# A four-block transformer on one core: biases as products, scores in four quadrants, values transposed in column tiles, new instruction orders

## The chip, the core and the metric

The kernel runs on one core of one Trainium2 chip. The metric is the device time of one execution in microseconds (us). A core has a matrix engine (TensorE, PE in the profile; its weight loads are listed apart as PEld), a vector engine (VectorE, DVE), a scalar engine (ScalarE, ACT), a general engine (GpSimd, POOL) and a sequencer that issues transfers (SyncE, SP). Each engine executes its own instructions in the order written, and they meet at semaphores.

## The reference, cut to what matters

The input x has 128 sequences of 64 tokens with 128 features, and so has the context. Four blocks are added to x one after the other, each on a layer norm of x:

```python
x = x + L0_xattn(ln(x), ctx)   # one head of 128 features, with biases bq, bk, bv
x = x + L0_ffn(ln(x))          # attention of 8 heads of 64 (no mask); for each head the best 2 of 5
                               # experts make its values, and the best 2 of 5 others its output
x = x + L1_xattn(ln(x), ctx, mask)   # 16 heads of 8, keys masked, biases bq, bk, bv, bo
x = x + L1_ffn(ln(x))          # bit_linear(silu(depthwise_conv(bit_linear(x, w1)) + conv_b), w2)
# bit_linear rounds each token's row to 8 bits by its largest value and the weights to -1, 0, 1
```

## The kernel before, in words

A tile is 128 tokens, two sequences, and there are 64 tiles. Names begin with the block: `a_` is the first attention, `b_` and `z_` the expert attention and its output, `c_` the attention of 16 heads, `d_` the quantised feed-forward. Each engine has a list of parts, such as `b_scores` on PE or `c_recips` on DVE, and each part of the steady loop stands there with a lag: `(4, c_values)` in pass k works on tile k - 4. So one pass of the loop, the period, takes every block one tile further, each on another tile. The loop covers the passes 8 to 61, 54 of them; before and after it come straight lists that fill and empty the pipeline (`fill`, `run`, `drain`). The order in the lists is written out by hand or by a planner outside, and nothing reorders it on the chip. Transfers are issued by SP from a list of the same kind.

The parts that matter here, with their lines:

- `d_turn` (L616) transposes the quantised row of the last block in PE, and `d_xt` (L398) on ACT copies it out three times. After `d_xt` ACT has 24 exponentials of 64 columns (`c_exps0`, `b_exp`, `c_exps1`, L455 and L470) and then `b_pt` (L462), which empties bank b1.
- `z_turn` (L734) writes that bank b1, so it waits for `b_pt`. Then come `z_down` (L741), whose result `z_end` (L1031, DVE) adds to x, and the layer norm statistics of it. One DVE instruction (`ln_vareps`, L937), one power on POOL (`ln_pow`, L327) and one more DVE instruction (`ln_negmean`, L943) serve the norms of three blocks at once; `b_norm` and `c_norm` (L504) on ACT then normalise.
- `b_turn`, `b_xt`, `b_gatevals` (L604, L390, L626) lead to the gates; ACT copies them (`b_gxs`, L409), DVE compares them (`b_compare`, L965) and goes on to `d_norm` ... `d_unscale` (L1084 to L1094), whose result `d_turn` of this pass needs.
- `c_values` (L747) multiplies the transposed probabilities of the 16 heads with the values. Each head's row sum comes as a ninth column. `c_recips` and `c_normalise` (L1044, L1048) divide, `c_turno` (L770) and `c_ot` (L500) transpose the result, and `c_down` (L774) projects it.
- `b_scores` (L665) has 16 products of 64 rows and 64 columns, which alternate between the two diagonal quarters of the array. Every 32-bit product is two matmul instructions in the trace.
- The bias of the convolution is a product of 3 rows (L658), the separation of the two sequences in the first attention one of 2 rows (L681), and the biases of the two attentions are added on POOL (`a_bias`, L333; `c_bias_add`, L354). The context is loaded twice (`load`, `load1`) and transposed twice (L624, L614).

## Time and profile before

| what | value |
|---|---|
| runs of the kernel before | 1304.34, 1305.44, 1305.7 us; median 1305.44 us |
| the profiled execution | 1305.55 us, its span 1303.8 us |
| PE busy | 1173.4 us, 90% |
| DVE busy | 1123.0 us, 86% |
| ACT busy | 1000.3 us, 77% |
| POOL busy | 731.3 us, 56% |
| granted PE clock, mean | 0.985 |

The span is from the first to the last instruction of the profiled execution, and 1.75 us of its time lie outside. Busy time counts an instruction from its start to its end; instructions of an engine overlap a little, so it is not the same as the time in which the engine could take nothing more.

### The profile page before, as it was taken

How to read it: one execution, taken by the hardware profiler on the slowest of the kernel's cores; microseconds unless marked ns; L12 is line 12 of the kernel's file. 1: busy time of each engine (PE TensorE's matmuls, PEld its weight loads, DVE VectorE, ACT ScalarE, POOL GpSimd, SP SyncE). 2: the span in 40 equal slices, each digit the busy share in tenths (PEclk: the TensorE clock that was granted, in tenths of full speed). 3: DMA queues.
4: the chain of work that ended last, by engine and by line, in shares of the span. 5: the costliest groups of instructions: out<-in, count | busy, mean ns of one | idle time of the engine just before them, and what ended most of it. 6: DMA issues, size and time to landing. Idle time of an engine off the chain costs nothing.

```text
span 1303.8 us, 36624 instructions
## 1 busy us (share of the span) xinstructions
PE 1173.4 (90%) x12884; PEld 868.2 (67%) x12884; DVE 1123.0 (86%) x3503; ACT 1000.3 (77%) x3586; POOL 731.3 (56%) x404
## 2 busy tenths in 40 slices
PE   4789999999999999999999999999999999999976
PEld 3566766766766676676676667667667676766652
DVE  4588998998889899889889989988988998998873
ACT  2478878788788888878878887787887888887762
POOL 2556556655655655665565565566556556556530
PEclk9899999999999999999999999999999999999996
DMA  3000000000000000000000000000000000000000
GB/s 85 16 8 18 10 17 16 8 16 16 8 16 16 12 12 16 16 8 16 16 10 14 16 16 9 16 16 8 16 16 8 16 16 14 10 16 14 8 6 7
DMA packets 45100, 19.73 MB, mean 15 GB/s; under 512 B 9541, under 2 KB 44679, under 8 KB 45066
## 3 DMA queue, kind: packets, MB, share of 16 engines
q1 hardware_dynamic: 44202, 19.03, 5.3%
q8 instruction: 19, 0.31, 0.1%
q10 hardware_dynamic: 864, 0.26, 0.1%
q14 instruction: 15, 0.12, 0.0%
HBM read 15.08 MB, written 4.19 MB: 15 GB/s over the span
## 4 chain that ended last, share of the span: by engine, by line
PE 50%; ACT 33%; DVE 7%; issue 5%; POOL 3%; SPq 0%; DMA 0%; DVEq 0%; POOLq 0%
PE bank L599 39%; ACT c_E L474 15%; PE bank L602 11%; ACT b_E L458 8%; ACT d_XP L383 3%; ACT b_PT L383 2%; POOL ln_r L330 2%; ACT b_O L383 1%; ACT b_xn L510 1%; DVE ln_mv L934 1%; ACT c_OT L383 1%; DVE b_cmp L970 1%; DVE ln_n L946 0%; DVE bank L1088 0%; DVE b_cmp L971 0%
## 5 line engine op out<-in xcount | busy, mean ns | idle before, releaser
L352 POOL TENSOR_TENSOR z_P<-b_O,b_cf 128x2560 f32<-128x2560 f32 x64 | 290.8, 4543 | 25.1 <-DVE b_cf L1027 25.1
L344 POOL TENSOR_TENSOR b_VP<-b_wv,b_GX 128x2560 f32<-128x2560 f32 x64 | 286.7, 4479 | 31.7 <-DVE b_wv L987 31.7
L336 POOL TENSOR_TENSOR a_xb<-xin,a_bv 128x128 f32<-128x128 f32 x64 | 29.1, 455 | 393.9 <-DVE x L962 393.9
L474 ACT ACTIVATE c_E<-bank,c_max 128x64 f32<-128x64 f32 x1024 | 233.6, 419 | 0.6 <-DVE c_max L998 0.6
L599 PE MATMUL bank<-W1K,d_XP 128*128 128x512 f32 x384 | 185.6, 620 | 0.0
L383 ACT ACTIVATE b_O<-bank 128x260 f32<-128x260 f32 x128 | 42.6, 384 | 135.0 <-PE bank L599 135.0
L599 PEld LDWEIGHTS bank<-W1K,d_XP 128*128 128x128 f32 x384 | 69.1, 193 | 78.1 <-issue 78.1
L458 ACT ACTIVATE b_E<-bank,b_max 128x64 f32<-128x64 f32 x512 | 116.7, 417 | 1.4 <-DVE b_max L993 1.2
L330 POOL TENSOR_TENSOR ln_r<-ln_v,halfneg 128x3 f32<-128x3 f32 x68 | 59.0, 868 | 83.9 <-DVE ln_v L941 80.0
L1005 DVE TENSOR_TENSOR z<-z_P 128x1280 f32<-128x1280 f32 x64 | 102.8, 1606 | 0.3 <-POOL z_P L352 0.3
L998 DVE TENSOR_REDUCE c_max<-bank 128x8 f32<-128x512 f32 x128 | 87.3, 684 | 10.6 <-PE bank L599 10.6
L383 ACT ACTIVATE c_PT<-bank 128x512 f32<-128x512 f32 x128 | 90.1, 706 | 0.4 <-PE bank L602 0.4
L970 DVE TENSOR_TENSOR b_cmp<-bank,b_GX 128x64 f32<-128x64 f32 (+3 forms) x256 | 55.8, 223 | 37.6 <-ACT b_GX L383 37.5
L1014 DVE TENSOR_TENSOR b_V<-b_VP 128x1024 f32<-128x1024 f32 x64 | 77.9, 1218 | 4.5 <-POOL b_VP L344 4.5
L602 PE MATMUL bank<-ident,c_E 128*128 128x128 f32 x512 | 77.0, 274 | 0.0
L383 ACT ACTIVATE d_XP<-bank 128x126 f32<-128x126 f32 (+1 forms) x192 | 39.2, 276 | 49.0 <-PE bank L602 49.0
L599 PE MATMUL bank<-b_K,b_Q 64*64 64x64 f32 x2048 | 73.5, 221 | 2.9 <-ACT b_Q L421 2.8
L599 PE MATMUL bank<-b_V,b_PT 64*64 64x65 f32 x2048 | 73.6, 220 | 0.6 <-DVE x L1033 0.6
L599 PE MATMUL bank<-c_V,c_PT 128*64 128x18 f32 x2048 | 71.3, 212 | 1.2 <-ACT c_PT L383 1.0
L599 PE MATMUL bank<-c_wo,c_OT 64*64 64x128 f32 x512 | 42.6, 280 | 32.6 <-ACT c_OT L383 32.5
L602 PE MATMUL bank<-ident,z_Z 128*128 128x128 f32 x192 | 34.7, 291 | 41.4 <-ACT b_PT L383 40.6
L599 PEld LDWEIGHTS bank<-b_K,b_Q 64*64 64x64 f32 x2048 | 64.8, 134 | 10.1 <-issue 3.9
(172 smaller groups left out, 3394.5 us busy)
## 6 DMA issues: line engine op xcount, KB each, us to landing
cin<-ctx_dram SPq DMA_DIRECT2D x128, 64.0 KB, 1.9
xin<-x_dram SPq DMA_DIRECT2D x64, 64.0 KB, 1.8
out_dram<-y SPq DMA_DIRECT2D x64, 64.0 KB, 1.6
mrow<-mask_dram SPq DMA_DIRECT2D x64, 4.1 KB
m_wk<-m_wk_dram SPq DMA_DIRECT2D x1, 256.0 KB, 2.9
...
```

What stands on the lines that cost most here:

```text
L330: sig(nc.gpsimd.tensor_tensor(ln_r[i][:, :], ln_v[:, :], halfneg[:, 0:1].broadcast_to([P, len(LN)]), ALU.pow), "ln_rstd")
L344: sig(nc.gpsimd.tensor_tensor(b_VP[:, :, :, :], g, v, ALU.mult), "b_VP")
L352: sig(nc.gpsimd.tensor_tensor(z_P[:, :, :, :], a, c, ALU.mult), "z_ZP")
L383: return sig(nc.scalar.activation(o, i_, ACT.Copy), name)
L458: last = nc.scalar.activation(b_E[:, g * SEQ:(g + 1) * SEQ], b0[:, g * SEQ:(g + 1) * SEQ], ACT.Exp, bias=b_max[:, g:g + 1])
L474: last = nc.scalar.activation(c_E[:, h, g % J4, g // J4, :], bk[:, g * SEQ:(g + 1) * SEQ], ACT.Exp, bias=c_max[:, h, g:g + 1])
L599: return nc.tensor.matmul(o, l, r, start=start, stop=stop)
L602: return nc.tensor.transpose(o, a, ident[:, :])
L970: v.tensor_tensor(b_cmp[:, :, 0:E - d, d - 1], raw[:, :, d:E], g[:, :, 0:E - d], ALU.is_gt)
L998: sig(v.tensor_reduce(c_max[:, b, :], bk[:, :].rearrange("p (j k) -> p j k", j=J1), AX, ALU.max, negate=True), f"c_max{b}")
L1005: sig(v.tensor_tensor(z_1[:, :, :, :], z_P[:, :, 0:4, :], z_P[:, :, 4:8, :], ALU.add), "z_1")
L1014: sig(v.tensor_tensor(b_V1[:, :, :, :], b_VP[:, :, 0:2, :], b_VP[:, :, 2:4, :], ALU.add), "b_V1")
```

## The change

- Biases as products: three new tiles hold a bias as three bf16 rows (`AB`, `OB`, and `CB` as before), padded with zeros to 128 rows, and `ones3` is their partner. The bias of the first attention's values is one more product in `a_proj`, the output bias of the 16-head attention one more in `c_down`; `a_bias` and `c_bias_add` on POOL are gone, and x for the residual is loaded a second time (`load2`). `batch_b` has 128 rows too.
- Scores in four quadrants: `b_scores` writes heads of j = 0, 1 to bank b0 and of j = 2, 3 to bank b1, with the output halves crossed, so that four consecutive products use four different quarters of the array. The maxima and the exponentials read both banks.
- 16-head values in column tiles: `c_values` has now the values as the stationary and the probabilities as the moving operand, in four tiles of 32 columns, and its result comes out transposed. Eight more products with `c_ones` write each head's sum to all of its rows, so `c_recips` takes the reciprocal of 128x128 elements instead of 128x16. `c_turno` and `c_ot` are gone.
- Context passed on by DMA: the transposed context of the first attention is copied to `ctxT` (`keep`) and from there to `c_CT` (`hand`), and the second load and the second transposition are gone.
- Gates: `b_masks` is gone, its comparison goes into `b_vgates` and `b_coef`; `b_tanh1` on ACT adds one to the gate.
- New orders in all five lists, with a few waits added (such as `need(dve, free, t)` in `clipped` and `inverse`) or made constant (`edge`). The memsets of the start have another order, and parts wait for 9 or 22 of them.

The diff, cut to its core (the lists of fill and drain are left out):

```diff
-        bank = [ctx.enter_context(nc.psum_tensor(f"bank{i}", [P, 512], F32)) for i in range(8)]
-        bA, b0, b1, b2, c0, c1, d0, d1 = bank
+        bank = [ctx.enter_context(nc.psum_tensor(f"bank{i}", [P, 512], F32)) for i in range(6)]
+        bA, b2, c0, c1, d0, d1 = bank
+        b01 = ctx.enter_context(nc.psum_tensor("bank_b01", [P, 1024], F32))
+        b0, b1 = b01[:, 0:512], b01[:, 512:1024]
...
+            def load2(t, i):
+                need(sp, "a_x1", t - 1)
+                sp.dma_start(xres[i][:, :], x_rows[bass.ds(t * TOK, TOK), :]).then_inc(r_in[i], 16)
...
+            def keep(t, i):
+                need(sp, "a_XT", t + 1)
+                earlier_dma(sp, ct_in, t, i, 2)
+                sp.dma_start(ctxT[i][:, :], a_XT[:, 1, :]).then_inc(t_in[i], 16)
+
+            def hand(t, i):
+                sp.wait_ge(t_in[i], one_dma(t, i))
+                sp.dma_start(c_CT[i][:, :], ctxT[i][:, :]).then_inc(ct_in[i], 16)
...
             run(sp, [
-                (-1, load), (2, load1), (5, store)])
+                (-1, load), (0, load2), (2, hand), (0, keep), (2, load1), (5, store)])
...
             run(pool, [
-                (5, rstd_x3), (4, c_bias_add), (2, b_vprod), (0, a_bias), (1, ln_pow), (2, z_prod)])
+                (5, rstd_x3), (2, b_vprod), (1, ln_pow), (2, z_prod)])
...
             def a_xt(t, i):
                 need(act, "a_T", t + 1)
+                earlier_dma(act, t_in, t, i, 1)
...
+            def b_tanh1(t, i):
+                need(act, "b_th", t + 1)
+                sig(nc.scalar.activation(b_t1[:, :], b_th[:, :], ACT.Copy, bias=1.0), "b_t1")
...
-            def c_ot(t, i):
-                need(act, "c_OT", t + 1)
-                copy(c_OT[:, :], c1[:, 0:P], "c_OTs")
...
             run(act, [
-                (2, b_qs), (2, b_ks), (0, a_norm), (5, d_xt), (4, c_exps0), (2, b_exp), (4, c_exps1), (2, b_pt),
-                (1, a_pt), (4, c_pt0), (3, z_t), (4, c_pt1), (5, d_tanh), (2, b_os), (4, c_ot), (0, a_xt),
-                (1, b_norm), (3, c_norm), (1, b_xt), (0, a_qkvs), (3, c_xt), (1, b_gxs), (5, d_gt), (1, b_tanh),
-                (3, c_masks), (3, c_qs), (3, c_vs), (0, a_exp)])
+                (0, a_norm), (2, b_ks), (1, a_exp), (1, a_pt), (5, d_xt), (4, c_exps0), (2, b_exp), (4, c_exps1),
+                (2, b_pt), (4, c_pt0), (3, z_t), (4, c_pt1), (5, d_tanh), (3, c_masks), (2, b_os), (0, a_xt),
+                (3, c_norm), (1, b_norm), (3, c_xt), (1, b_xt), (0, a_qkvs), (3, c_vs), (1, b_gxs), (5, d_gt),
+                (1, b_tanh), (1, b_tanh1), (1, b_qs), (3, c_qs)])
...
-                turn(c0[:, 0:P], c_xn[:, :])
-                sig(turn(c0[:, P:2 * P], cin1[i][:, :]), "c_T")
+                sig(turn(c0[:, 0:P], c_xn[:, :]), "c_T")
...
-                sig(mm(bA[:, 2 * P:3 * P], a_XT[:, 1, :], a_wv[:, :]), "a_qkv")
+                mm(bA[:, 2 * P:3 * P], a_XT[:, 1, :], a_wv[:, :], True, False)
+                sig(mm(bA[:, 2 * P:3 * P], ones3[:, :], AB[:, :], False, True), "a_qkv")
...
-                mm(d1[:, :], onesb[0:3, :], CB[:, :], True, False)
+                mm(d1[:, :], ones3[:, :], CB[:, :], True, False)
...
-                for j in range(J0):
+                for j in range(J0 // 2):
                     for b in range(2):
                         toks = slice(b * SEQ, (b + 1) * SEQ)
-                        for hh in range(2):
-                            rows = slice(64 * hh, 64 * hh + 64)
-                            last = mm(b0[rows, (2 * j + b) * SEQ:(2 * j + b + 1) * SEQ],
-                                      b_Q[rows, j, toks], b_K[rows, j, toks])
+                        at = slice((2 * j + b) * SEQ, (2 * j + b + 1) * SEQ)
+                        for half, bk in enumerate((b0, b1)):
+                            for hh in range(2):
+                                rows, out = slice(64 * hh, 64 * hh + 64), slice(64 * (hh ^ half), 64 * (hh ^ half) + 64)
+                                jj = j + half * (J0 // 2)
+                                last = mm(bk[out, at], b_Q[rows, jj, toks], b_K[rows, jj, toks])
...
-                for g in range(J1):
+                for m in range(2):
                     for s in range(2):
-                        rows = slice(64 * s, 64 * s + 64)
-                        last = mm(c0[rows, g * 2 * VW:(g + 1) * 2 * VW], c_PT[:, g, rows],
-                                  c_V[:, J4 * (2 * s + g // J4) + g % J4, :, :].rearrange("p b d -> p (b d)"))
+                        for k in range(4):
+                            mm(c0[32 * k:32 * k + 32, m * SEQ:(m + 1) * SEQ], c_V[:, k + 4 * m, 32 * s:32 * s + 32],
+                               c_PT[:, 2 * k + s, m * SEQ:(m + 1) * SEQ], s == 0, s == 1)
+                for s in range(2):
+                    for k in range(4):
+                        last = mm(c0[32 * k:32 * k + 32, P:2 * P], c_ones[:, s, :], c_PT[:, 2 * k + s, :], s == 0, s == 1)
                 sig(last, "c_O")
...
-            def c_turno(t, i):
-                need(pe, "c_n", t + 1)
-                sig(turn(c1[:, 0:P], c_ON[:, :, :, :].rearrange("p b j d -> p (b j d)")), "c_OT")
...
+            def c_down(t, i):
+                need(pe, "c_n", t + 1)
+                mm(c0[:, 0:P], ones3[:, :], OB[:, :], True, False)
+                for m in range(2):
+                    for b in range(2):
+                        rows = slice(64 * b, 64 * b + 64)
+                        last = mm(c0[rows, 0:P], c_OT[:, m * SEQ:(m + 1) * SEQ], c_wo[:, m, b, :], False, m == 1)
                 sig(last, "c_out")
...
             run(pe, [
-                (4, c_turnp0), (3, z_turn), (4, c_turnp1), (1, a_mix), (3, z_down), (4, c_values), (2, b_values),
-                (4, c_turno), (0, a_turn), (4, c_down), (1, b_turn), (0, a_proj), (3, c_turn), (1, b_gatevals),
-                (5, d_turng), (0, a_scores), (3, c_proj), (1, b_queries), (1, b_keys), (3, c_scores), (4, d_turn),
-                (5, d_down), (1, b_scores), (0, a_turnp), (4, d_hidden), (1, b_turnp)])
+                (1, b_turn), (3, c_proj), (1, b_gatevals), (5, d_turng), (0, a_scores), (1, b_queries), (1, b_keys),
+                (3, c_scores), (0, a_turnp), (4, d_turn), (0, a_mix), (5, d_down), (1, b_scores), (4, d_hidden),
+                (3, c_turnp0), (1, b_turnp), (2, z_turn), (3, c_turnp1), (2, z_down), (3, c_values), (1, b_values),
+                (-1, a_turn), (3, c_down), (2, c_turn), (-1, a_proj)])
...
-                sig(v.tensor_scalar(b_mask[:, :], b_rank[:, :], 1.5, None, ALU.is_lt), "b_mask")
...
+                sig(v.scalar_tensor_tensor(b_wv[:, :], b_rank[:, 0:NG], 1.5, b_t1[:, :], ALU.is_lt, ALU.mult), "b_wv")
...
-                sig(v.reciprocal(c_r[:, :, :].unsqueeze(3), c_out[:, :, :, HD:VW]), "c_r")
+                sig(v.reciprocal(c_r[:, :], c0[:, P:2 * P]), "c_r")
...
-                sig(v.tensor_tensor(c_ON[:, :, :, :].rearrange("p b j d -> p j b d"), c_out[:, :, :, 0:HD],
-                                    c_r[:, :, :].unsqueeze(3).broadcast_to([P, J1, 2, HD]), ALU.mult), "c_n")
+                sig(v.tensor_tensor(c_OT[:, :], c0[:, 0:P], c_r[:, :], ALU.mult), "c_n")
...
             run(dve, [
-                (2, b_maxes), (4, c_max1), (3, z_sum), (2, b_vsum), (3, z_end), (-1, bn_x), (1, a_end), (3, bn_x2),
-                (4, c_recips), (1, bn_x1), (3, aggr_x2), (-1, aggr_x), (1, aggr_x1), (4, c_normalise), (1, ln_vareps),
-                (5, d_silu), (2, b_recips), (1, ln_negmean), (2, b_coef), (5, d_gabsmax), (5, d_grsc), (4, c_end),
-                (4, bn_x3), (5, d_grcp), (5, d_gscale), (4, aggr_x3), (4, vareps_x3), (1, b_compare), (0, a_max),
-                (1, b_ranks), (3, c_spread), (1, b_masks), (4, d_norm), (1, b_vgates), (4, d_absmax), (4, d_rsc),
-                (4, d_rcp), (4, d_scale), (4, d_unscale), (3, c_max0), (0, a_recip), (5, d_gcoef), (5, d_end)])
+                (1, a_recip), (2, b_maxes), (4, c_max1), (3, z_sum), (2, b_vsum), (3, z_end), (-1, bn_x), (1, a_end),
+                (3, bn_x2), (4, c_recips), (1, bn_x1), (-1, aggr_x), (3, aggr_x2), (1, aggr_x1), (4, c_normalise),
+                (1, ln_vareps), (5, d_silu), (2, b_recips), (1, ln_negmean), (2, b_coef), (4, c_end), (4, bn_x3),
+                (4, aggr_x3), (4, vareps_x3), (5, d_gabsmax), (5, d_grsc), (5, d_gcoef), (5, d_grcp), (5, d_gscale),
+                (3, c_spread), (1, b_compare), (0, a_max), (1, b_ranks), (1, b_vgates), (4, d_norm), (4, d_absmax),
+                (4, d_rsc), (4, d_rcp), (4, d_scale), (4, d_unscale), (3, c_max0), (5, d_end)])
```

## Rows read from the trace of the kernel before

**Rows 1.** The page: busy time per engine, and the chain that ended last.

```profile
PE 1173.4 (90%) x12884; PEld 868.2 (67%) x12884; DVE 1123.0 (86%) x3503; ACT 1000.3 (77%) x3586; POOL 731.3 (56%) x404
PE 50%; ACT 33%; DVE 7%; issue 5%; POOL 3%; SPq 0%; DMA 0%; DVEq 0%; POOLq 0%
```

**Rows 2.** PE's waits, 400 to 1000 us: total us, times, longest.

```profile
PE bank L602 <- ACT b_PT L383: 20.3, 32, 0.7
PE bank L599 <- ACT c_OT L383: 16.6, 31, 0.5
```

**Rows 3.** Timeline of PE: start us, us, line and operation, [idle before <-releaser].

```profile
699.73 1.09 PE L599 MATMUL bank<-c_KM,c_Q 32*64 32x256 f32 x16
700.76 0.33 PE L602 MATMUL bank<-ident,d_q 128*128 128x128 f32 x1
701.25 1.15 PE L599 MATMUL bank<-b_K,b_Q 64*64 64x64 f32 x32
...
702.59 0.39 PE L599 MATMUL bank<-CB,onesb 3*128 3x512 bf16 x1
...
707.29 0.52 PE L602 MATMUL bank<-ident,z_Z 128*128 128x128 f32 x3 [0.68 <-ACT b_PT L383]
...
709.26 1.11 PE L599 MATMUL bank<-c_V,c_PT 128*64 128x18 f32 x32
...
713.14 0.33 PE L602 MATMUL bank<-ident,b_xn 128*128 128x128 f32 x1
...
714.19 0.84 PE L599 MATMUL bank<-m_wg,b_XT 128*128 128x400 f32 x2
...
716.63 1.06 PE L599 MATMUL bank<-b_XT,m_wq 128*128 128x128 f32 x8
...
720.15 0.33 PE L602 MATMUL bank<-ident,d_q 128*128 128x128 f32 x1 [0.23 <-DVE d_q L1096]
...
739.27 0.33 PE L602 MATMUL bank<-ident,d_q 128*128 128x128 f32 x1
```

**Rows 4.** Timeline of ACT, the same columns.

```profile
701.13 0.61 ACT L383 ACTIVATE d_XP<-bank 128x128 f32<-128x128 f32 x3 [0.64 <-PE bank L602]
...
706.34 0.81 ACT L383 ACTIVATE b_PT<-bank 128x512 f32<-128x512 f32 x1
...
712.60 0.49 ACT L510 ACTIVATE b_xn<-x,ln_n,ln_r 128x128 f32<-128x128 f32 x1
713.00 0.48 ACT L510 ACTIVATE c_xn<-x,ln_n,ln_r 128x128 f32<-128x128 f32 x1
```

**Rows 5.** Timeline of DVE, the same columns.

```profile
710.42 0.26 DVE L1046 RECIPROCAL c_r<-bank 128x16 f32<-128x16 f32 x1
...
711.26 0.17 DVE L941 TENSOR_SCALAR ln_v<-ln_mv 128x3 f32<-128x3 f32 x1
...
712.40 0.16 DVE L946 SCALAR_TENSOR_TENSOR ln_n<-ln_mv,ln_r 128x3 f32<-128x3 f32 x1
...
715.67 0.27 DVE L970 TENSOR_TENSOR b_cmp<-bank,b_GX 128x64 f32<-128x64 f32 x1 [0.56 <-ACT b_GX L383]
...
717.14 0.74 DVE L1042 SCALAR_TENSOR_TENSOR c_KM<-bank,c_bk,jmask 128x512 f32<-128x512 f32 x1
717.79 0.48 DVE L981 TENSOR_SCALAR b_mask<-b_rank 128x80 f32<-128x80 f32 x1
...
719.74 0.35 DVE L1096 TENSOR_SCALAR d_q<-bank,d_s 128x128 f32<-128x128 f32 x1
```

**Rows 6.** Groups of instructions by shape: count, busy us, mean ns, idle before.

```profile
L1075 DVE RECIPROCAL d_s<-d_s 128x1 f32<-128x1 f32 x128 | 19.9, 156 | 2.3
L1046 DVE RECIPROCAL c_r<-bank 128x16 f32<-128x16 f32 x64 | 16.4, 256 | 6.6 <-PE bank L599 0.4
L1056 DVE TENSOR_TENSOR x<-bank,c_xb 128x128 f32<-128x128 f32 x64 | 18.0, 282 | 2.2 <-PE bank L599 1.5 <-DVE wstat L900 0.6
```

**Rows 7.** Busy time by stretch: us, then PE, PEld, DVE, ACT, POOL, clock.

```profile
400.00:600.00 200.00, 186.30 (x2116) 139.11 (x2114) 180.11 (x565) 161.76 (x579) 116.73 (x63) 1.00 0.05 13
```

More of the change, by code:

```diff
@@ L800, in _ @@
-                (4, b_values), (2, c_turno), (6, a_turn), (2, c_down), (5, b_turn), (6, a_proj), (3, c_turn),
-                (5, b_gatevals), (1, d_turng), (6, a_scores), (3, c_proj), (5, b_queries), (5, b_keys), (3, c_scores),
-                (2, d_turn), (1, d_down), (5, b_scores), (6, a_turnp), (2, d_hidden), (5, b_turnp), (3, c_turnp0),
-                (4, z_turn), (3, c_turnp1), (6, a_mix), (4, z_down), (3, c_values), (5, b_values), (3, c_turno),
-                (7, a_turn), (3, c_down), (6, b_turn), (7, a_proj), (4, c_turn), (6, b_gatevals), (2, d_turng),
@@ new lines, in _ @@
+                (4, a_turn), (3, b_turn), (4, a_proj), (3, b_gatevals), (1, c_turn), (3, b_queries), (1, c_proj),
+                (4, a_scores), (3, b_keys), (1, c_scores), (3, b_scores), (0, late_end), (0, d_turn), (0, d_hidden),
+                (4, a_turnp), (3, b_turnp), (1, c_turnp1), (1, c_turnp0), (2, z_turn), (4, a_mix), (2, z_down),
+                (1, c_values), (3, b_values), (5, a_turn), (1, c_down), (5, a_proj), (4, b_turn), (2, c_turn),
+                (4, b_gatevals), (5, a_scores), (0, d_turng), (4, b_queries), (2, c_proj), (4, b_keys), (0, d_down),
@@ new lines, in _ @@
+                (2, c_scores), (5, a_turnp), (1, d_turn), (4, b_scores), (1, d_hidden), (5, a_mix), (4, b_turnp),
+                (2, c_turnp0), (3, z_turn), (2, c_turnp1), (3, z_down), (2, c_values), (4, b_values), (6, a_turn),
+                (2, c_down), (3, c_turn), (6, a_proj), (5, b_turn), (3, c_proj), (5, b_gatevals), (1, d_turng),
+                (6, a_scores), (5, b_queries), (5, b_keys), (3, c_scores), (6, a_turnp), (2, d_turn), (6, a_mix),
+                (1, d_down), (5, b_scores), (2, d_hidden), (3, c_turnp0), (5, b_turnp), (4, z_turn), (3, c_turnp1),
@@ new lines, in _ @@
+                (4, z_down), (3, c_values), (5, b_values), (7, a_turn), (3, c_down), (4, c_turn), (7, a_proj),
+                (6, b_turn), (4, c_proj), (6, b_gatevals), (2, d_turng), (7, a_scores), (6, b_queries), (6, b_keys),
+                (4, c_scores), (7, a_turnp), (3, d_turn), (7, a_mix), (2, d_down), (6, b_scores), (3, d_hidden),
+                (4, c_turnp0), (6, b_turnp), (5, z_turn), (4, c_turnp1), (5, z_down), (4, c_values), (6, b_values),
+                (8, a_turn), (4, c_down), (5, c_turn), (8, a_proj)])
@@ L815, in _ @@
-                (-5, c_proj), (-3, b_gatevals), (-3, b_keys), (-2, a_scores), (-7, d_turng), (-5, c_scores),
-                (-3, b_queries), (-7, d_down), (-3, b_scores), (-6, d_turn), (-2, a_turnp), (-6, d_hidden),
-                (-3, b_turnp), (-5, c_turnp0), (-4, z_turn), (-5, c_turnp1), (-2, a_mix), (-4, z_down),
-                (-5, c_values), (-1, a_turn), (-3, b_values), (-5, c_turno), (-1, a_proj), (-5, c_down), (-2, b_turn),
-                (-4, c_turn), (-1, a_scores), (-2, b_gatevals), (-4, c_proj), (-6, d_turng), (-2, b_keys),
@@ new lines, in _ @@
+                (-1, a_proj), (-2, b_gatevals), (-4, c_proj), (-1, a_scores), (-2, b_keys), (-6, d_turng),
+                (-4, c_scores), (-1, a_turnp), (-2, b_queries), (-6, d_down), (-1, a_mix), (-2, b_scores),
+                (-5, d_turn), (-5, d_hidden), (-2, b_turnp), (-4, c_turnp1), (-3, z_turn), (-3, z_down),
+                (-4, c_turnp0), (-2, b_values), (-4, c_values), (-1, b_turn), (-4, c_down), (-1, b_gatevals),
+                (-3, c_turn), (-1, b_queries), (-5, d_turng), (-3, c_proj), (-5, d_down), (-1, b_keys),
```

503 lines of the change are left out of this document (253 added, 250 removed).

## The prediction

> **What bounds the kernel now.** I read the page's busy times and its chain first, then PE's waits, then the timelines of all engines over one pass. PE is 90% busy, and the chain is half PE and a third ACT [rows 1]: that looks like a kernel bound by its products. The steady passes say something narrower. Two moments of `d_turn` two passes apart, 700.76 and 739.27, give a period of 19.25 us [rows 3]. In 600 us PE waits for two things in nearly every pass: for `b_PT` (20.3 us in 32 times) and for `c_OT` (16.6 in 31) [rows 2]. So one pass is a ring through several engines, and I cut it at three moments of one pass, all PE's: D, `d_turn` at 700.76; z, `z_turn` at 707.29; G, `b_gatevals` at 714.19; and again D at 720.15 [rows 3].
>
> - D to z, 6.53 us, is ACT. The transposition ends at 701.09, ACT starts its three copies at 701.13 after 0.64 us of waiting, then come 24 exponentials, `b_pt` starts at 706.34 and ends at 707.15, and `z_turn`, which had waited 0.68 us, starts [rows 3, 4].
> - z to G, 6.90 us: `z_turn`, `z_down`, the sum and statistics on DVE, `ln_v` at 711.26, the power on POOL, `ln_n` at 712.40 [rows 5], `b_xn` at 712.60 [rows 4], `b_turn` at 713.14, G [rows 3].
> - G to D, 5.96 us, is DVE: after 1.48 us the gates are in SBUF and the comparison starts at 715.67, having waited 0.56 us; `d_q` ends at 720.09, and `d_turn`, which had waited 0.23 us, starts [rows 3, 5].
>
> The sum is 19.39 us for this pass. Time that PE saves inside a stretch in which it waits at the end anyway is worth nothing; what counts is what happens to the three stretches.
>
> **PE's own work.** `b_scores`: 32 matmuls take 1.15 us [rows 3], about 0.06 us per pair with the last one's own latency of 0.27 left out; if four quarters work at once, 8 groups of 0.06 take the place of 16 pairs and 0.46 us go. The opposite bound is nothing. That four can overlap is seen on the 32-row products: 16 matmuls of 256 columns take 1.09 us, while 8 of 128 columns on the whole array take 1.06 [rows 3]; one after another the first would be near 16 x 0.22. `c_turno` and the context's transposition cost 0.1 to 0.2 us each, the products with 2 and 3 rows at most 0.3 each more than with 128 (the one of 3 rows starts at 702.59, 0.19 after `b_scores` and a transposition have gone through, and takes 0.39 [rows 3]). The new bias products cost about 0.06 each. `c_values`: before, 16 pairs of 0.06; after, 8 groups of four with 64 columns (0.06) and 4 groups with 128 (0.11, from 8 in 1.06 less the latency), 0.9 us again if four column tiles overlap. In all PE loses some 1.4 us of work per pass (bounds 0.5 and 1.8).
>
> **D to z.** The list of ACT from `d_xt` to `b_pt` is the same, the exponentials are the same 24. 6.53 us stay. PE has less to do before `z_turn` (`b_scores` and the bias product are shorter, though `a_mix` has moved in), so its wait there grows from 0.68 to about 1.5 us: most of what the quadrants save is lost here.
>
> **z to G.** Two things make it longer.
>
> First, the reciprocal. `c_recips` stands ahead of the statistics and of `ln_v` on DVE, as before, and now has 128 elements per partition instead of 16. The trace has reciprocals of 1 element at 156 ns and of 16 at 256 ns [rows 6], so 6.7 ns per further element, and 127 of them give 1.00 us. The lower end is that of a plain operation on 128x128 from PSUM, 282 ns [rows 6]; I take 1.00, since the slope is that of the same operation. `ln_v` then comes 0.75 us later: before it was z + 3.97 [rows 3, 5], after it is z + 4.72. Its start is set by the end of `c_values`, which I hold at the same 0.9 us, and `z_down` starts no earlier, because it waits for ACT to copy the result of `z_turn`; that `a_mix` no longer stands between them gains nothing.
>
> Second, the order. From `ln_v` to the end of `ln_n` it is 1.30 us [rows 5]. ACT now normalises `c_xn` first, then `b_xn`; the first starts 0.04 later and takes 0.48 [rows 4]. PE's list has `c_down`, `c_turn`, `a_proj`, `b_turn`, `c_proj`, `b_gatevals`. `c_turn` waits for `c_xn`, until z + 4.72 + 1.30 + 0.52 + 0.06 = z + 6.60, and everything behind it in the list waits too: `c_turn` 0.11, `a_proj` 6 matmuls at 0.11 and the bias 0.06, `b_turn` 0.11 to 0.17, `c_proj` 6 at 0.11, with switches in all 1.7 us. G comes at z + 8.30, against 6.90. `c_down` itself ends near z + 5.5 (its operand is ready at z + 4.8, its place in the list at z + 4.3), so about 1.0 us of PE's idle time stands before `c_turn`. `a_proj` would have fitted there; the list doesn't put it there. The wait for `c_OT` (0.53 us a time [rows 2]) is gone, but replaced by 0.5 us for `c_n` and by this one.
>
> **G to D.** `c_proj` is out of it (0.7 us of PE), and on DVE `c_spread` now stands ahead of the comparison, in the time in which DVE waited: 0.65 us less (717.14 to 717.79). `b_masks` is gone; its row shows 0.48 us, of which 0.3 come off, because `b_vgates` must wait for the ranks instead. So 4.42 us from the comparison to the end of `d_q` become 3.5, with the added waits 3.55 [rows 5]. Then D is G + 1.48 + 3.55 + 0.06 = G + 5.1. PE's own work from G to D comes to about 5.0 (5.96 less 0.23, 0.7 and some 0.3 for `batch_b`, more 0.2 for `a_turnp`), so it hides just under it.
>
> **Off the path.** The three DMAs per tile more than before on SP (`load2`, `keep`, `hand`) each have several us to land, as all their partners are issued a third of a pass or more ahead; were one late, `a_xt` or `c_proj` would wait, both on the path. POOL loses 1 us per pass of short additions and had idle time. ACT loses `c_ot` and half of `c_xt`, gains `b_tanh1`, and waits in front of `d_xt` and the norms; uncovered, `b_tanh1` would cost 0.15 us.
>
> **Sum.** 6.53 + 8.30 + 5.10 = 19.93 us against 19.39, 0.54 more per pass; 54 passes of the loop give 29 us. Fill and drain have the same links with idle engines; the start has more memsets but earlier releases, and I take nothing for both. The profiled execution has a span of 1303.8 and 1.75 us around it: 1303.8 + 29 + 1.8 = 1335 us. It stands 0.1 us from the median of the runs, so nothing is corrected.
>
> **Rivals.**
>
> - A, the engines set the pace: the ring is cut somewhere that I read as tied (c_xn early enough), and PE's and DVE's savings count. DVE has 180.11 us busy of 200 [rows 7], 17.3 per pass; with 0.75 more for the reciprocal, 0.2 less for the mask and some 0.8 of waits between dependent operations it needs 18.7. 54 x -0.55 = -30: 1275 us. For it speaks that PE is 90% busy; against it that each link of the ring is a wait seen in the rows.
> - B, the reciprocal costs 0.28 us: the ring is 19.21, 54 x -0.18 = -10, 1296 us. Against it the slope in rows 6.
> - C, four column tiles overlap only in pairs, as the two do now: `c_values` takes 1.8 us, the reciprocal starts 0.9 later, +49 us more: 1384 us. No row shows four column tiles. The Trainium skill ("TensorE: Matmul & The Clock Gate", Part 3, measured speedup) has three column tiles at 2.38 times the speed of one, which speaks against C; no row here shows it.
> - D, the context doesn't come in time: `c_proj` waits for `hand`, from which point the path grows by each us that it is late; over 1366.
>
> **How the numbers follow.** My forecast has 0.56, A 0.22, B 0.09, C 0.09, D 0.04. The forecast's own range is 1316 to 1354: the reciprocal from 0.7 to 1.1 us, the order's part from 1.0 to 1.4. The range for 8 in 10 reaches from 1268 (into A) to 1366 (short of C). What can't be told from no change is 0.2%, 2.6 us: same 0.05, most of it between B and the forecast; faster 0.29 (A, B and a little), slower 0.66.
>
> **What would show it.** In the timeline: `c_r` at about 1.0 us; PE idle before `c_turn` for about 1 us with ACT `c_xn` as its releaser; a wait of 1.5 us before `z_turn`; the comparison 3.5 us before the end of `d_q`; D to D 19.8. The forecast is wrong if `c_r` is under 0.5 us, if PE has no wait at `c_turn`, if D to z is not 6.5, or if the period is that of DVE's work with no idle time.

## The result, and the profile after

The changed kernel takes 1384.6 us (1382.0 to 1385.4), the kernel before 1305.6 us in the same comparison: a ratio of 1.0617, 95% interval 1.059 to 1.0645. The change makes the kernel slower, as forecast, but by 79 us, where 29 were forecast, and outside the range of 1268 to 1366. One of the four runs of the kernel before, at 1640.9 us, fell in a slower state and is left out of the ratio.

The page of the changed kernel: busy times, then the chain that ended last.

```profile
PE 1139.2 (83%) x13844; PEld 828.3 (60%) x13908; DVE 1170.7 (85%) x3444; ACT 999.8 (72%) x3586; POOL 673.7 (49%) x286
PE 27%; issue 25%; ACT 22%; POOL 15%; DVE 9%; SPq 1%; DMA 0%; POOLq 0%; DVEq 0%; ACTq 0%
```

PE is busy 34 us less than in [rows 1], in a span that is 76 us longer. DVE is busy 48 us more. What PE waits for in the steady passes (400 to 1000 us; total us, times, longest):

```profile
PE bank L632 <- ACT c_xn L539: 29.9, 29, 1.1
PE bank_b L632 <- ACT b_PT L408: 29.9, 30, 1.0
PE bank L629 <- DVE c_OT L1087: 8.4, 29, 0.3
```

The first line is new against [rows 2]: 1 us in every pass. The second was 20.3 us before. PE's timeline over one pass (start us, us, line and operation, [idle before <-releaser]), to be laid beside [rows 3]:

```profile
703.00 0.27 PE L632 MATMUL bank<-ident,d_q 128*128 128x128 f32 x1
703.52 0.49 PE L629 MATMUL bank<-a_V,a_PT 128*128 128x128 f32 x2 [0.26 <-ACT a_PT L408]
703.85 0.39 PE L629 MATMUL bank<-W2T,d_GT 128*128 128x128 bf16 x4
704.17 0.69 PE L629 MATMUL bank_b<-b_K,b_Q 64*64 64x64 f32 x32
705.09 2.74 PE L629 MATMUL bank<-W1K,d_XP 128*128 128x512 f32 x6 [0.23 <-issue]
...
709.67 0.52 PE L632 MATMUL bank_b<-ident,z_Z 128*128 128x128 f32 x3 [0.96 <-ACT b_PT L408]
...
711.63 0.66 PE L629 MATMUL bank<-c_PT,c_V 128*32 128x64 f32 x32
712.10 0.62 PE L629 MATMUL bank<-c_PT,c_ones 128*32 128x128 f32 x16
...
714.62 0.66 PE L629 MATMUL bank<-c_wo,c_OT 128*64 128x128 f32 x8
716.21 0.33 PE L632 MATMUL bank<-ident,c_xn 128*128 128x128 f32 x1 [0.93 <-ACT c_xn L539]
...
717.90 0.84 PE L629 MATMUL bank<-m_wg,b_XT 128*128 128x400 f32 x2
...
723.08 0.30 PE L632 MATMUL bank<-ident,d_q 128*128 128x128 f32 x1
```

The three cuts of the prediction are all here: D to z 6.67 us, z to G 8.23, G to D 5.18, together 20.08. The links forecast were 6.53, 8.30 and 5.10. DVE's timeline in the same pass:

```profile
704.38 0.35 DVE L1150 SCALAR_TENSOR_TENSOR y<-bank,d_s,x 128x128 f32<-128x128 f32 x1 [0.74 <-PE bank L629]
704.65 0.15 DVE L997 RECIPROCAL a_small<-a_small 128x1 f32<-128x1 f32 x1
704.93 0.69 DVE L1032 TENSOR_REDUCE b_max<-bank_b 128x8 f32<-128x512 f32 x1
...
712.79 0.96 DVE L1083 RECIPROCAL c_r<-bank 128x128 f32<-128x128 f32 x1
...
714.15 0.26 DVE L1087 TENSOR_TENSOR c_OT<-bank,c_r 128x128 f32<-128x128 f32 x1
714.33 0.17 DVE L983 TENSOR_SCALAR ln_v<-ln_mv 128x3 f32<-128x3 f32 x1
...
722.64 0.35 DVE L1132 TENSOR_SCALAR d_q<-bank,d_s 128x128 f32<-128x128 f32 x1
```

`c_r` takes 0.96 us instead of 0.26 [rows 5], and from there to `d_q` DVE has 36 rows of which only two follow idle time (0.27 and 0.15 us): DVE's own list has become nearly as long a path as the ring through `c_xn`, the way from `ln_v` over `ln_n`, `c_xn` and `c_turn` to G.

A single pass is not the whole loop. The first and the 55th `d_turn` of a stretch of 54 passes, before and then after:

```profile
144.67 0.33 PE L602 MATMUL bank<-ident,d_q 128*128 128x128 f32 x1
...
1180.06 0.33 PE L602 MATMUL bank<-ident,d_q 128*128 128x128 f32 x1
```

```profile
151.69 0.27 PE L632 MATMUL bank<-ident,d_q 128*128 128x128 f32 x1
...
1256.35 0.30 PE L632 MATMUL bank<-ident,d_q 128*128 128x128 f32 x1
```

Before, a pass is 1035.39 / 54 = 19.17 us; after, 1104.66 / 54 = 20.46 us. That is 1.28 per pass and 69 of the 76 us of span; the other 7 lie in the fill and the drain (5 of them before the first `d_turn`, which comes at 91.8 instead of 87.0 us). All periods below are taken from the moments of `d_turn` in the same way. After has three kinds of pass: 20.07 us and 20.43 in turn (the ordinary passes, 20.25 in the mean), and every sixth, in place of a 20.43, is 21.88; the one behind it is 19.96. In the sixth the clock falls. Busy time by stretch of the changed kernel, for PE alone (us, PE busy, granted clock as a share of 2.4 GHz, DMA share, GB/s), in an ordinary pass and around the fall:

```profile
716.00:718.80 2.80, 2.59 (x18) 1.00 0.09 25
731.00:736.50 5.50, 4.14 (x97) 1.00 0.04 12
736.50:740.50 4.00, 3.94 (x17) 0.57 0.01 1
740.50:745.00 4.50, 4.45 (x44) 1.00 0.00 0
```

PE's timeline there shows what it costs:

```profile
729.82 0.52 PE L632 MATMUL bank_b<-ident,z_Z 128*128 128x128 f32 x3 [1.03 <-ACT b_PT L408]
...
736.56 0.33 PE L632 MATMUL bank<-ident,c_xn 128*128 128x128 f32 x1 [1.13 <-ACT c_xn L539]
736.72 0.55 PE L629 MATMUL bank<-a_XT,a_wq 128*128 128x128 f32 x2
737.07 0.64 PE L629 MATMUL bank<-a_XT,a_wk 128*128 128x128 f32 x2
...
739.52 1.20 PE L629 MATMUL bank<-m_wg,b_XT 128*128 128x400 f32 x2
...
744.95 0.33 PE L632 MATMUL bank<-ident,d_q 128*128 128x128 f32 x1
```

After waits of 1.03 and 1.13 us the granted clock goes to its lower level of 1.2 GHz, and from `c_turn` to G it is 2.96 us instead of 1.69; DVE's comparison then waits 1.21 us for the gates, so here PE's speed sets the end. The clock is back at 2.4 GHz before the pass ends. The two waits do not mark this pass: every second pass has the same two, 1.03 and 1.13 us, and the clock falls in one out of three of them.

### The profile page after: what moved, and what is told of

The parts are those of the page before. It is cut to its first block, busy times and chain, and to the rows that moved or that the text cites. A ratio compares the mean times of both kernels' runs of the same rounds, so it can differ in the third digit from the quotient of the medians.

```text
span 1380.1 us, 39237 instructions
## 1 busy us (share of the span) xinstructions
PE 1139.2 (83%) x13844; PEld 828.3 (60%) x13908; DVE 1170.7 (85%) x3444; ACT 999.8 (72%) x3586; POOL 673.7 (49%) x286
## 4 chain that ended last, share of the span: by engine, by line
PE 27%; issue 25%; ACT 22%; POOL 15%; DVE 9%; SPq 1%; DMA 0%; POOLq 0%; DVEq 0%; ACTq 0%
PE bank L629 17%; POOL b_VP L377 9%; ACT c_E L507 5%; PE bank_b L629 5%; ACT b_E L491 4%; POOL ln_r L368 4%; PE bank L632 3%; PE bank_b L632 2%; ACT b_O L408 2%; ACT c_xn L539 1%; ACT b_Q L453 1%; DVE d_g L1141 1%; DVE b_max L1032 1%; ACT z_ZT L408 1%; ACT b_PT L408 1%
## 5 line engine op out<-in xcount | busy, mean ns | idle before, releaser
L491 ACT ACTIVATE b_E<-bank_b,b_max 128x64 f32<-128x64 f32 x512 | 112.1, 337 | 9.1 <-DVE b_max L1032 4.9
L408 ACT ACTIVATE b_O<-bank_b 128x260 f32<-128x260 f32 x64 | 24.7, 386 | 117.5 <-PE bank L629 117.5
L632 PE MATMUL bank_b<-ident,z_Z 128*128 128x128 f32 x192 | 33.9, 287 | 59.0 <-ACT b_PT L408 58.9
L632 PEld LDWEIGHTS bank<-ident,c_E 128*128 128x128 f32 x512 | 62.0, 142 | 32.2 <-issue 30.0
L539 ACT ACTIVATE c_xn<-x,ln_n,ln_r 128x128 f32<-128x128 f32 x64 | 31.5, 492 | 61.6 <-DVE ln_n L988 61.6
L632 PE MATMUL bank<-ident,c_xn 128*128 128x128 f32 x64 | 20.8, 325 | 60.7 <-ACT c_xn L539 60.2
L629 PE MATMUL bank<-c_KM,c_Q 32*64 32x256 f32 x1024 | 70.8, 391 | 0.0
L629 PE MATMUL bank_b<-b_XT,m_wq 128*128 128x128 f32 x512 | 70.6, 281 | 0.0
L629 PE MATMUL bank<-m_wo,z_ZT 128*128 128x128 f32 x384 | 61.0, 296 | 10.2 <-ACT z_ZT L408 1.9
L629 PE MATMUL bank_b<-b_XT,m_wk 128*128 128x128 f32 x512 | 68.0, 276 | 0.0
```

The source lines that it names most:

```text
L408: return sig(nc.scalar.activation(o, i_, ACT.Copy), name)
L491: last = nc.scalar.activation(b_E[:, g * SEQ:(g + 1) * SEQ], (b0, b1)[g // 4][:, g % 4 * SEQ:(g % 4 + 1) * SEQ], ACT.Exp, bias=b_max[:, g: ...
L629: return nc.tensor.matmul(o, l, r, start=start, stop=stop)
L632: return nc.tensor.transpose(o, a, ident[:, :])
```

## The experiments

Each kernel was compared with the kernel before in three rounds. "Pass" is the mean of the 54 passes of the profiled execution.

| label | time us | ratio (95%) | pass us |
|---|---|---|---|
| after | 1384.6 | 1.0617 (1.059 to 1.0645) | 20.46 |
| e_cheap | 1331.1 | 1.0194 (1.0175 to 1.0213) | 19.65 |
| e_aproj | 1373.2 | 1.0521 (1.0501 to 1.054) | 20.29 |
| e_late | 1367.6 | 1.0475 (1.0455 to 1.0494) | 20.21 |
| h_values | 1374.6 | 1.0522 (1.0501 to 1.0544) | 20.21 |
| q_only | 1310.4 | 1.0036 (1.0017 to 1.0056) | 19.18 |
| o_old | 1297.9 | 0.9944 (0.9925 to 0.9962) | 19.05 |
| o_new | 1345.3 | 1.0318 (1.0284 to 1.0352) | 19.72 |
| e_pairs | 1384.8 | 1.0615 (1.0581 to 1.0649) | 20.49 |
| n_cheap | 1304.3 | 0.9991 (0.9978 to 1.0003) | 19.10 |
| n_region | 1396.7 | 1.0704 (1.0685 to 1.0722) | 20.68 |
| v1 | 1363.4 | 1.0442 (1.0421 to 1.0463) | 20.24 |
| n_region2 | 1357.0 | 1.0369 (1.0343 to 1.0394) | 19.93 |

**e_cheap: the reciprocal's price.** In the changed kernel:

```diff
-                sig(v.reciprocal(c_r[:, :], c0[:, P:2 * P]), "c_r")
+                sig(v.tensor_scalar(c_r[:, :], c0[:, P:2 * P], 1.0, None, ALU.mult), "c_r")
```

> The changed kernel with one DVE instruction exchanged: in place of the reciprocal of 128x128 elements a multiplication by one of the same shape, so that the row sums are not inverted (that division is left out of the result). Theory (the reciprocal stands on the ring of every pass): its 0.96 us become about 0.28, the even passes fall from 20.07 to 19.4 us, PE waits less before c_turn, so that the clock drops every sixth pass are gone too, mean period 19.6 instead of 20.46, about 1337 us. Rival 1 (only the drops of the clock cost): 0.24 us a pass, 1372 us. Rival 2 (the reciprocal is hidden beside PE's waits): 1385 us.

1331.1 us. The theory held: 53 us of the 79 hang on this one instruction, which takes 0.29 us as a multiply and 0.96 as a reciprocal. The ordinary passes became 0.60 us shorter (20.25 to 19.65), which is 32 us of it; 7 lie before and behind the 54 passes, and 11 more are that there is no pass with a lowered clock in the steady loop any more, although both long waits remain (PE's waits, 400 to 1000 us, as all such rows from here on):

```profile
PE bank_b L632 <- ACT b_PT L408: 30.3, 30, 1.0
PE bank L632 <- ACT c_xn L539: 26.3, 30, 1.0
```

**e_aproj: something to do during the wait for `c_xn`.**

```diff
-                (-1, a_turn), (3, c_down), (2, c_turn), (-1, a_proj)])
+                (-1, a_turn), (3, c_down), (-1, a_proj), (2, c_turn)])
```

> The changed kernel with two neighbours exchanged in PE's loop list: a_proj ahead of c_turn, so that it fills PE's wait for c_xn. Theory of the prediction (what stands behind c_turn in PE's list sets G): G comes 0.3 us earlier, and the clock no longer drops: 20.46 to 19.9 us a pass, 1355 us. Rival (from the reciprocal to d_q DVE has work without a gap, and PE's order hides under it): the even passes stay at 20.0, only the clock's 0.24 us a pass come back: 1372 us.

1373.2 us: the rival was right. PE's wait at `c_turn` went from 0.93 us to at most 0.2, in every second pass:

```profile
PE bank L632 <- ACT c_xn L539: 3.2, 15, 0.2
```

But z to G fell only from 8.33 (the mean of the ordinary passes) to 8.19, and G to D rose from 5.22 to 5.36: the ordinary passes of e_aproj are 20.09 and 20.45 us, 20.27 in the mean, the 20.25 of the changed kernel. One pass with a lowered clock is left, the first of the 54. Taking PE's wait away gains nothing by itself, since DVE's list comes to the same end; the 11 us are the clock.

**e_late: the reciprocal behind the statistics.**

```diff
-                (3, bn_x2), (4, c_recips), (1, bn_x1), (-1, aggr_x), (3, aggr_x2), (1, aggr_x1), (4, c_normalise),
-                (1, ln_vareps), (5, d_silu), [...]
+                (3, bn_x2), (1, bn_x1), (-1, aggr_x), (3, aggr_x2), (1, aggr_x1), (1, ln_vareps), (4, c_recips),
+                (4, c_normalise), (5, d_silu), [...]
```

> The changed kernel with c_recips and c_normalise moved behind ln_vareps in DVE's loop list; no instruction more or less. Theory A (the chain over ln_v, POOL, ln_n and c_xn binds): ln_v comes 1.0 us earlier, the period falls by 0.7 or more, about 1340 us or less. Theory B (DVE's own work from the end of c_values to d_q binds): only its 0.27 us of waiting for ln_r and the clock's 0.24 us go, 1357 us; the comparison starts with no wait for b_GX.

1367.6 us, nearer to the second theory and 11 over it. `ln_v` is no longer behind the reciprocal, but the ordinary pass, 20.18 in the mean, is only 0.07 us below 20.25: the wait is shared out anew (0.7 us for `c_OT`, 0.5 for `c_xn`), and the 0.96 us stay in DVE's list. Again one pass with a lowered clock is left, the first. Between these two places it hardly matters where the reciprocal stands; that it is there does.

**h_values: the changed kernel with the values as before.** `c_values`, `c_turno`, `c_ot` and the 128x16 reciprocal are those of before, all else is as changed:

```diff
-                (-1, a_turn), (3, c_down), (2, c_turn), (-1, a_proj)])
+                (3, c_turno), (-1, a_turn), (3, c_down), (2, c_turn), (-1, a_proj)])
...
-                sig(v.reciprocal(c_r[:, :], c0[:, P:2 * P]), "c_r")
+                sig(v.reciprocal(c_r[:, :, :].unsqueeze(3), c_out[:, :, :, HD:VW]), "c_r")
```

> The changed kernel with one part undone: the values of the 16 heads as before (16 products of 18 columns, 128x16 reciprocals, c_turno on PE, c_ot on ACT), the output bias still a product, all orders as after with c_turno ahead of a_turn and c_ot behind b_os. Theory (the reciprocal's size is the main cost, the added PE and ACT work is beside waits): mean period about 19.6, 1337 us, and the clock stays at 1.00 in the loop. Rival (the column tiles save what the transposition and its copy cost, and the orders alone make it slow): 1380 us or more.

1374.6 us: 38 over the theory, and nearer to the rival's 1380. The cheap reciprocal came back, and yet the pass is 20.21. New waits took its place: DVE's for the output of `c_down` (first row), and PE's at `c_turn` for DVE's sum on that output and for `c_OT`:

```profile
DVE x L1062 <- PE bank L595: 16.8, 30, 0.7
```

```profile
PE bank L598 <- DVE x L1062: 14.6, 30, 0.5
PE bank L595 <- ACT c_OT L408: 14.3, 30, 0.5
```

With the transposition and its copy back in between, `c_down` ends later, and in the new order `c_turn`, and all that stands behind it up to G, comes after `c_down` and after `c_end` on DVE. So the new orders are a cost of their own, as the next three runs confirm; how they come to it is read from these waits.

**q_only: the kernel before with the four quadrants alone.**

```diff
-                for j in range(J0):
+                for j in range(J0 // 2):
...
+                        for half, bk in enumerate((b0, b1)):
```

> The kernel before with one part of the change: the scores of the 8 heads in four quadrants (two banks, maxima and exponentials reading both), everything else as before. Theory (what PE saves between d_turn and z_turn is lost in its wait for b_pt): b_scores takes 0.7 instead of 1.15 us, the wait before z_turn grows from 0.65 to 1.1 us, time within 3 us of before, 1306. Rival (PE's busy time is the bound): 54 times 0.46 us less, 1281 us.

1310.4 us, no gain, as expected: PE is busy 546.5 us in 600 instead of 560.1, its wait for `b_PT` grows from 20.3 us [rows 2] to 29.4 in the same stretch, and the pass stays what it was (19.18 against 19.17). The 5 us more than before lie ahead of the loop: the first `d_turn` comes at 91.6 us instead of 87.0.

**o_old and o_new: all parts of the change in the orders of before** and with the waits that belong to those, o_old without the column tiles, o_new with them. Of the list of PE in the changed kernel and in o_new:

```diff
-                [...] (3, c_down), (2, c_turn), (-1, a_proj), (1, b_turn), (3, c_proj), (1, b_gatevals), [...]
+                [...] (4, c_down), (1, b_turn), (0, a_proj), (3, c_turn), (1, b_gatevals), [...], (3, c_proj), [...]
```

> All parts of the change but the column tiles (values, reciprocals, c_turno and c_ot as before), with the orders of before: their lists, without the parts that are gone and with b_tanh1 behind b_tanh; the waits that go with the old orders are restored. Theory (the new orders cost most of what the reciprocal doesn't): D to z 6.5, z to G 6.95, G to D 5.4, period 18.9 against 19.17, about 1290 us. Rival (another part, such as the waits and register work added for the DMAs, costs it): 1320 us or more.

> All parts of the change with the orders of before (c_turno and c_ot taken out of them). Theory (the reciprocal costs 0.7 us a pass on the ring whatever the order, the new orders some 0.5): period 19.6, 1328 us. Rival 1 (the new orders are what makes the reciprocal expensive, as PE's queue behind c_turn): the same as with the values as before, 1290 us. Rival 2 (the new orders are the best for the new parts): 1385 us or more.

o_old takes 1297.9 us, 8 over what was expected (D to z 6.48 and z to G 6.96 as said, G to D 5.61 where 5.4 was), and is the only kernel of this study that is clearly faster than the one before, by 0.6%. o_new takes 1345.3, 17 over what was expected: some 7 of them are the pass, 19.72 for 19.6, the others lie outside the loop. Together with the two kernels in the new orders they make a square:

| | values as before | column tiles |
|---|---|---|
| orders of before | 1297.9 | 1345.3 |
| new orders | 1374.6 | 1384.6 |

Column tiles cost 47 us in the old orders and 10 in the new; the new orders cost 77 us with plain values and 39 with column tiles. Either is a loss by itself, and the two overlap. Both delay the same moment, G: from z it comes at 6.96 in o_old, 7.62 in o_new, 8.20 in h_values and 8.33 in the changed kernel. The 10 us of the lower row are mostly the clock: the ordinary passes of the changed kernel, 20.25, are hardly longer than those of h_values, 20.21, which has none with a lowered clock.

**e_pairs: the scores in two quarters at a time.** In the changed kernel the loops over `half` and `j` are exchanged.

```diff
-                for j in range(J0 // 2):
-                    for b in range(2):
+                for half, bk in enumerate((b0, b1)):
+                    for j in range(J0 // 2):
```

> The changed kernel with the loops of b_scores exchanged: first all products of bank b0, then all of b1, so that two quarters of the array alternate and never four. Same results in the same places. Theory (that time is lost before z_turn): b_scores 1.15 us instead of 0.69, the wait before z_turn falls from 1.0 to 0.5, and DVE's b_maxes starts 0.4 later beside ACT's exponentials: 1385 us, at most 10 more from DVE. Rival (PE's work is the bound): 1385 + 25 = 1410 us.

1384.8 us, as expected, but not for the reason expected: `b_scores` takes 0.98 us and not 1.15, and the wait before `z_turn` stays at 1.0. The trace shows two effects that cancel: the ordinary passes are longer (20.34 and 20.63, since DVE waits up to 0.4 us for the scores), and none has a lowered clock. The total alone would have said that the quarters do nothing. What makes the passes longer is the way from the maxima (`b_max`) over the exponentials (`b_E`) to z, to which n_region2 below comes back. The rows of e_pairs, where D is 706.46 and z 713.39:

```profile
708.65 0.69 DVE L1032 TENSOR_REDUCE b_max<-bank_b 128x8 f32<-128x512 f32 x1 [0.39 <-PE bank_b L629]
709.38 1.75 ACT L491 ACTIVATE b_E<-bank_b,b_max 128x64 f32<-128x64 f32 x8 [0.31 <-DVE b_max L1032]
```

**n_cheap: o_new with the multiply of e_cheap in place of the reciprocal.**

> All parts of the change but the orders, which are those of before, and the reciprocal of the 128x128 divisors replaced by a multiply by one of the same shape (the division is left out). With the reciprocal the same orders took 1345.3 us, a pass 19.72. Theory: the reciprocal (0.96 us against about 0.28 for a plain operation of that shape) stands in the ring of a pass, so a pass falls by 0.68 to about 19.05 and the kernel to about 1308. Rival: the reciprocal lies beside other work in the old orders, and the 47 us between column tiles and plain values come from DVE's waits for the products: then 1335 to 1345 and a pass of 19.6 to 19.7.

1304.3 us, against the theory's 1308: of the 47 us between o_old and o_new 41 are the reciprocal. The other parts of the column tiles, among them the products, the sums by `c_ones` and `c_down` in halves, cost 6.

**n_region: o_new with the new order between `c_down` and the comparison alone,** on PE, ACT and DVE.

```diff
-                [...] (4, c_down), (1, b_turn), (0, a_proj), (3, c_turn), (1, b_gatevals), [...], (3, c_proj), [...]
+                [...] (4, c_down), (3, c_turn), (0, a_proj), (1, b_turn), (3, c_proj), (1, b_gatevals), [...]
```

> All parts of the change with the orders of before, except one region of the loop in the new order: on PE c_turn, a_proj, b_turn and c_proj ahead of b_gatevals, on ACT c_norm ahead of b_norm and the transposed copies ahead of b_gxs, on DVE c_spread ahead of b_compare. Theory: this region alone makes what the new orders cost (39 us), through the piece from z_turn to b_gatevals, which grows from 7.6 to about 8.2 us: a pass of 20.2 to 20.4, 1375 to 1385 us. Rival: the cost lies in the rest of the new orders (the attention's exponentials, c_recips and the end of stage d), and this region is neutral: a pass of at most 19.8, 1340 to 1350 us.

1396.7 us, over both. PE's waits name another mechanism than the one I had in mind:

```profile
PE bank L635 <- DVE x L1097: 47.6, 29, 1.7
```

`c_turn` writes the bank that `c_down` wrote, so it waits until DVE's `c_end` (L1097) has read it, and in DVE's old order `c_end` stands behind `d_gabsmax` and `d_grsc`. The new order on PE needs `c_end` early on DVE.

**n_region2: the same with `c_end` moved up.**

```diff
-                (5, d_gabsmax), (5, d_grsc), (4, c_end), (4, bn_x3), (5, d_grcp), (5, d_gscale), (4, aggr_x3), [...]
+                (4, c_end), (4, bn_x3), (4, aggr_x3), (4, vareps_x3), (5, d_gabsmax), (5, d_grsc), (5, d_grcp), [...]
```

> The kernel with the one region in the new order, and in addition DVE's c_end and the three statistics behind it ahead of d_gabsmax, as in the changed kernel. Without that c_turn waited 1.7 us for c_end, a pass was 20.60 and the kernel 1396.7 us. Theory: c_turn then waits for c_xn, the piece from z_turn to b_gatevals falls from 8.9 to 8.2 as in the changed kernel, a pass to 19.9 to 20.1, 1358 to 1372 us; so this region with its c_end makes most of what the new orders cost over 1345.3, and the rest of the new lists the remainder to 1384.6. Rival: the region is neutral once c_end is in place (a pass of at most 19.75, 1348 us or less), and the cost lies in the rest of the lists.

1357.0 us, 1 us under the theory's range: its links came as it said, its account of the total did not. z to G is 8.30 (7.62 in o_new), G to D 5.15 (5.63), D to z 6.49: a pass of 19.93, within 0.05 us the links of the prediction's sum, but in another kernel than the one it was made for. So this region costs 0.2 us a pass or 12 us, a third of the 39. Of the other 27, 11 are the lowered clock, and the rest, 17, is seen in the links of the changed kernel's ordinary passes: z to G and G to D differ from these by 0.03 and 0.07, but D to z, which I had held at 6.53, is 6.71 there. The rows that say why, of n_region2, PE's first:

```profile
710.31 0.33 PE L635 MATMUL bank<-ident,d_q 128*128 128x128 f32 x1 [0.31 <-DVE d_q L1137]
```

```profile
711.15 0.35 DVE L1155 SCALAR_TENSOR_TENSOR y<-bank,d_s,x 128x128 f32<-128x128 f32 x1
711.67 0.69 DVE L1038 TENSOR_REDUCE b_max<-bank_b 128x8 f32<-128x512 f32 x1 [0.17 <-PE bank_b L632]
```

Here `y` starts 0.84 us after D and `b_max` 1.36. In the changed kernel they start at 1.38 and 1.93 (704.38 and 704.93, D at 703.00), after a wait of 0.74 us for PE. PE's rows name the cause: `a_mix` now stands between `d_turn` and `d_down`, it waits 0.26 us for `a_PT`, and `d_down`, of which `y` is made, comes after it. `b_max` stands behind `y` in DVE's list, and the exponentials of `b_E` behind `b_max`. ACT's rows, of the changed kernel (D 703.00, z 709.67) and of n_region2 (D 710.31, z 716.74):

```profile
705.66 1.75 ACT L491 ACTIVATE b_E<-bank_b,b_max 128x64 f32<-128x64 f32 x8
```

```profile
712.73 1.83 ACT L492 ACTIVATE b_E<-bank_b,b_max 128x64 f32<-128x64 f32 x8
```

`b_E` starts at D + 2.66 in the first, 0.04 us after `b_max` has ended, at D + 2.42 in the second, where `b_max` had ended before, and at D + 2.92 in e_pairs. Each time z is 4.01 us after it. So the second half of the way, from `b_max` to z, is shown by e_pairs, which moved the scores and with them `b_max`. The first half, that `a_mix` delays `b_max`, I read from the rows; no run moved `a_mix` alone.

**v1: an attempt at a faster order on o_old,** with `b_pt` ahead of the second half of `c`'s exponentials and the statistics ahead of `c_recips`, which goes behind `d_gabsmax`; on PE `c_values` comes later too, and `c_down` behind `b_gatevals`.

```diff
-                [...] (4, c_exps0), (2, b_exp), (4, c_exps1), (2, b_pt), (1, a_pt), (4, c_pt0), (3, z_t), [...]
+                [...] (4, c_exps0), (2, b_exp), (1, a_pt), (2, b_pt), (4, c_pt0), (3, z_t), (4, c_exps1), [...]
```

> All parts of the change but the column tiles, with the orders of before except that b_pt goes ahead of c_exps1 on ACT, z_turn ahead of what stood between, and ln_vareps ahead of c_recips on DVE. The same with the plain orders took 1297.9 us, a pass 19.05. Theory: the piece from d_turn to z_turn gets shorter by what stood in front of it and nothing takes its place: a pass of 18.4 to 18.8, 1265 to 1285 us. Rival: c_values and c_out come later by as much, and DVE waits for them: 1298 or more.

1363.4 us: the rival, which had said 1298 or more. D to z did get shorter (5.80 instead of 6.48), and G to D grew from 5.61 to 7.29. DVE shows what is late next, the output of the 16-head attention:

```profile
DVE x L1111 <- PE bank L638: 39.4, 30, 1.3
```

## Why the prediction was right in sign and wrong in size

The profiled execution after is 1380.1 + 1.8 us, 47 above the 1335 forecast; it is the fastest of the four runs, and the median is 2.6 us longer. Point by point:

- **The base, 12 us, wrong.** The sum was set against one pass of 19.39 us, but the mean of 54 is 19.17. The pass that I cut had a G to D of 5.96, the mean is 5.72. The neighbouring period in [rows 3] was 19.12, and I had both. The step "0.54 more per pass" should have been 0.76 by its own links.
- **The reciprocal, right.** 1.00 us forecast, 0.96 measured, and `ln_v` at z + 4.66 (714.33) where z + 4.72 was forecast. In the trace after, the 127 further elements take (956 - 159) / 127 = 6.3 ns each, where the slope from before was 6.7. Rival B's reciprocal of 0.28 us did not happen; e_cheap, which has an operation of 0.29 us in its place, takes 1331.1 us and not B's 1296, since the other misses are in it too.
- **The wait at `c_turn`, right in size, not in what it does:** about 1.0 us forecast, 0.93 to 1.13 measured, z to G 8.23 against 8.30. The wait for `c_OT` was to be 0.5 and is 0.3. But the prediction had D follow from G alone ("D is G + 1.48 + 3.55 + 0.06"). e_aproj took the wait away, G came 0.14 us earlier, and D did not: DVE's list from `c_r` to `d_q` ends at the same time as the way through G.
- **"6.53 us stay", wrong by 0.18 us, 10 us in all.** I looked at ACT's list only, found the exponentials unchanged, and did not follow who releases them: `a_mix` was moved ahead of `d_down`, and by the rows its wait reaches `b_E` through `y` and `b_max`. The wait of 1.5 us before `z_turn` was forecast in one piece and came in three, before `a_mix`, `d_hidden` and `z_turn`: 0.26 + 0.23 + 0.96 = 1.45. The first of them was not free.
- **G to D, 0.12 us too short, 7 us in all** (5.22 against 5.10). Part of that and of D to z is every second pass, which in all is 0.36 us longer. I put this down to the instructions of DVE's own sequencer at the turn of the loop, which carries two passes, but no run shows it; in the rows of such a pass `a_recip`, which the new list puts first, starts after 0.16 us of idle time, which the profile gives to "issue", and `ln_v` is at z + 4.85 instead of z + 4.66.
- **The clock, 11 us, not foreseen.** The forecast put a second wait of 1 us into a pass that had one of 0.7, and took all PE's durations at the clock before. Every sixth pass pays 1.45 us for it, and the next gets 0.11 of them back.
- **Fill and drain, 7 us, wrong:** "I take nothing for both".

12 + 10 + 7 + 11 + 7 = 47 us; the 0.03 us of z to G over the forecast in the mean would be 2 more, and is within the rounding of the others. About half of the miss is in mis-sized terms (base, G to D, fill and drain) and half in steps that were left out: the clock and the path through `b_max`. That the kernel would be slower, through the reciprocal and through the new order up to G, was foreseen for reasons that e_cheap and n_region2 bear out.

Of the rivals, A (the engines set the pace, 1275) had a true half: e_aproj and e_late show DVE's list in a tie with the ring. But it is a tie at 20.2 us, not at 18.7: DVE is busy 527 us of the 600 from 400 to 1000, 18.0 us a pass, and the other 2.5 are more than the 0.8 that A allowed between its instructions; 0.74 of them are `y` waiting for PE. C named 1384, and the time came out there, but its mechanism did not happen: the 32 + 16 products of `c_values` take 1.09 us (711.63 to 712.72), with 16 of 128 columns in 0.62, where 8 on the whole array take 1.06 [rows 3]. So four column tiles do overlap; the speedup of 2.38 times that the Trainium skill ("TensorE: Matmul & The Clock Gate", Part 3, measured speedup) has for three column tiles points the same way, and no run here has three. A total that matches a rival is no proof of it. D did not happen: no wait for `c_CT` is among PE's waits, and `hand` lands in 1.8 us.

What stays open: what decides whether the clock falls. The changed kernel has such passes, every sixth; n_region has three among the 54 and v1 three, e_aproj and e_late only the first. But e_cheap, n_region2, o_new and e_pairs have waits of about 1 us before `z_turn` and before the first transposition of a norm, and none of their 54 passes has a lowered clock, and in v1 the clock also falls once between 400 and 1000 us, where no wait of PE is over 0.7 us. So the length of the two waits does not decide it. Open too is what brings the first `d_turn` 5 us later: q_only has it as late (91.6 us) without the new start and the added DMAs, at a mean granted clock of 0.59 from 40 to 60 us where the kernel before has 0.83; the changed kernel has 0.84 there.
